# Low keys by DMA, projections inside the ranking stage, a prepare stage that only counts: a graph attention kernel on one core

## The edit

- `constants`: ACT, which did nothing there, fills `acc` by two activations with scale 0 and copies source and destination into `meta`; the POOL memset and two DVE copies go. DVE adds `neg_lo` (the low keys negated, f32) and `neg_row`.
- `prepare` only counts, in 13 rounds of 8 steps. In five of the 8 steps DVE makes `hot_lo` as before, each in a buffer of its own; in steps 1, 4 and 6 ACT makes it, as relu(1 - (iota - lo)^2), by 8 Square activations with `neg_lo` as bias and one Relu. DVE makes all `hot_hi`. Ahead of this the low keys are turned by PE and stored to DRAM as `lo_by_tile`.
- `rank`: DVE no longer makes `hot_lo`, and PE no longer turns it. ACT makes both forms two steps ahead (`lo_hots`): 8 Squares and a Relu for `hot_lo`, and one Square and one Relu of 1024 columns for `hot_lo_t`, from `lo_rows`, which SP loads by a DMA that spreads 2 KB over all partitions. The projections run here, one bucket for every two steps: `turn_x` on PE in even steps, `keep_x` on ACT and `project` on PE in odd ones, biases and the q parts on DVE (`queries`) and ACT (`part0`, `part1`), loads and stores on SP. SP's loads now wait for `table_ready`.
- `in_fours` keeps eight steps out of the loop instead of four at the end; a few semaphores of DVE are joined.

```diff
-            pool.memset(acc[:], 0.0)
...
+        @block.scalar
+        def _(act):
+            act.wait_ge(filled, 4)
+            for m in range(2):
+                act.activation(acc[:, m].rearrange("p b w -> p (b w)"), c["ones"][:, 0:1].broadcast_to([P, B * W]),
+                               ACT.Identity, scale=0.0)
...
+            act.copy(r["meta"][:, :, 0], src_c[:])
+            act.copy(r["meta"][:, :, 2], dst_c[:])
...
+            def square(k, i):
...
+                for t in range(G):
+                    ins = act.activation(off2[:, i, t, :], c["iota_r"][:], ACT.Square,
+                                         bias=r["neg_lo"][:, ds((R * k + v) * G + t, 1)])
+                ins.then_inc(squared, 1)
+
+            def hot(k, i):
+                act.wait_ge(squared, len(theirs) * k + i + 1)
+                if not first(k):
+                    act.wait_ge(hot_used, R * (k - 1) + theirs[i] + 1)
+                act.activation(hot_of[:, i], off2[:, i], ACT.Relu, bias=1.0, scale=-1.0).then_inc(hot_of_ready, 1)
...
+                if v in ours:
+                    dve.tensor_tensor(hot_lo[:, ours.index(v)], c["iota_g"][:], bcast(r["lo"][:, at], 1, P), ALU.is_equal)
+                dve.tensor_tensor(hot_hi[:, v], c["iota_g"][:, 0:BC, :], bcast(r["hi"][:, at], 1, BC), ALU.is_equal
+                                  ).then_inc(hot_ready, 1)
...
+            def turn_x(k, v):
+                b, i = bucket(k, v), v // 2
+                pe.wait_ge(x_in[i], 32 * (k + 1))
+                if not until(k, v, 2):
+                    pe.wait_ge(q_added, b)
+                pe.transpose(project_ps[:, 0:P], x_rows[:, i, :], c["ident"][:]).then_inc(x_turned, 1)
+
+            def project(k, v):
+                pe.wait_ge(x_kept, bucket(k, v) + 1)
+                pe.matmul(project_ps[:, P:P + 2 * D], x_t[:], c["w_kvq"][:, 0:2 * D], start=True, stop=True)
+                pe.matmul(project_ps[:, P + 2 * D:], x_t[:], c["w_kvq"][:, 2 * D:], start=True, stop=True).then_inc(projected, 1)
...
             def step(k, v):
-                if not last(k, v):
-                    turn_lo(*ahead(k, v))
                 count_up(k, v)
...
+            def lo_hots(k, v):
+
+                s, u = 4 * k + v, v % 2
+                if not until(k, v, 1):
+                    act.wait_ge(lo_kept, s)
+                for t in range(G):
+                    ins = act.activation(off2[:, t, :], c["iota_r"][:], ACT.Square, bias=r["neg_lo"][:, ds(s * G + t, 1)])
+                ins.then_inc(squared, 1)
+                act.wait_ge(lo_in[v], 16 * (k + 1))
+                act.activation(off2_t[:], lo_rows[:, v], ACT.Square, bias=c["neg_row"][:, 0:1]).then_inc(squared_t, 1)
+                act.wait_ge(squared, s + 1)
+                if not until(k, v, 2):
+                    act.wait_ge(next_ready, s - 1)
+                act.activation(hot_lo[:, u], off2[:], ACT.Relu, bias=1.0, scale=-1.0).then_inc(lo_ready, 1)
...
-                act.copy(hot_lo_t[:, v], turn_ps[:]).then_inc(lo_kept, 1)
+                act.activation(hot_lo_t[:, v], off2_t[:], ACT.Relu, bias=1.0, scale=-1.0).then_inc(lo_kept, 1)
...
-                if more:
-                    next_lo(*two)
```

More of the change, by code:

```diff
@@ L299, in in_pairs, with in_rounds, prepare @@
     step(steps // 2 - 1, 1)
[L302 to L323, removed]
+def in_rounds(eng, step, rounds, of):
+    for v in range(of):
+        step(0, v)
+    with eng.Fori(1, rounds) as k:
+        for v in range(of):
+            step(k, v)
+def prepare(nc, c, r, cnt, rec_dram, merge_dram, lo_dram):
+    R = 8
+    ours = [v for v in range(R) if v not in (1, 4, 6)]
+    theirs = [1, 4, 6]
+    first = lambda k: isinstance(k, int) and k == 0
     per = ROWS // P // G
     mper = B * P // P // 2
[L326 to L329, removed]
+    full, left = CI // P, CI % P
+    assert ROWS == P * per * G and B % 2 == 0 and SI % R == 0 and 0 < left
     with ExitStack() as ctx:
@@ L356, in _ @@
         def _(sp):
[L357 to L365, removed]
+            sp.wait_ge(lo_kept, 1)
+            sp.dma_start(lo_dram[0:full * P, :].rearrange("(j p) e -> p j e", p=P), lo_cols[:, 0:full, :]).then_inc(lo_out, 16)
+            sp.dma_start(lo_dram[full * P:CI, :], lo_cols[0:left, full, :]).then_inc(lo_out, 16)
+            sp.wait_ge(lo_out, 32)
         @block.gpsimd
         def _(pool):
-            pool.memset(x_rows[:], 0.0).then_inc(x_zeroed, 1)
             pool.memset(zerob[:], 0.0).then_inc(zeroed, 1)
@@ L518, in _ @@
+            in_rounds(dve, step, SI // R, R)
             dve.wait_ge(counted, 1)
@@ L592, in _, with in_fours @@
             mm.then_inc(summed, 1)
-def in_fours(eng, step, steps):
-    whole = (steps - 4) // 4
+def in_fours(eng, step, steps, spare=4):
+    whole = (steps - spare) // 4
     for k in range(2):
@@ L628, in rank @@
     last = lambda k, v: fixed(k) and 4 * k + v == SI - 1
+    bucket = lambda k, v: 2 * k + v // 2
+    among = lambda b: not isinstance(b, int) or 0 <= b < B
     with ExitStack() as ctx:
@@ L708, in _ @@
         def _(pe):
-            def turn_lo(k, v):
-                s = 4 * k + v
-                pe.wait_ge(hot_ready, s + 1)
-                if not until(k, v, 1):
-                    pe.wait_ge(lo_kept, s)
-                for t in range(G):
-                    mm = pe.transpose(turn_ps[:, t, :], hot_lo[:, v, t, :], c["identb"][:])
-                mm.then_inc(lo_turned, 1)
             def turn_edges(k, v):
@@ L797, in step @@
                     slots(*behind(k, v))
-            turn_lo(0, 0)
+                if among(bucket(k, v)):
+                    if v % 2 == 0:
+                        turn_x(k, v)
+                    else:
+                        project(k, v)
             turn_edges(0, 0)
-            in_fours(pe, step, SI)
+            in_fours(pe, step, SI, 8)
             slots((SI - 1) // 4, (SI - 1) % 4)
@@ L832, in step @@
                 act.copy(bias_t[:, u, :], bias_ps[0:GH, 0:P]).then_inc(bias_t_kept, 1)
+                if not (last(k, v) or last(*ahead(k, v))):
+                    lo_hots(*ahead(*ahead(k, v)))
+                if v % 2 == 1:
+                    b = bucket(k, v)
+                    if among(b):
+                        keep_x(k, v)
+                    if among(b - 1):
+                        part0(b - 1, (v // 2 + 1) % 2)
+                    if among(b - 2):
+                        part1(b - 2, v // 2)
             act.wait_ge(table_ready, 1)
-            keep_lo(0, 0)
+            lo_hots(0, 0)
+            lo_hots(0, 1)
             keep_edges(0, 0)
-            in_fours(act, step, SI)
+            in_fours(act, step, SI, 8)
         @block.vector
```

338 lines of the change are left out of this document (168 added, 170 removed).

## The program it belongs to

```python
q = (x @ q_w.T + q_b).reshape(n, HEADS, HEAD_DIM)
k = (x @ k_w.T + k_b).reshape(n, HEADS, HEAD_DIM)
v = (x @ v_w.T + v_b).reshape(n, HEADS, HEAD_DIM)
row, col = (edge_index[0], edge_index[1])          # row = src, col = dst
scores = jnp.einsum('ehd,ehd->eh', q[row], k[col]) / jnp.sqrt(jnp.float32(HEAD_DIM))
scores = scores + edge_emb @ eb_w.T + eb_b
seg_max = jax.ops.segment_max(scores, row, num_segments=n)
exp_scores = jnp.exp(scores - seg_max[row])
seg_sum = jax.ops.segment_sum(exp_scores, row, num_segments=n)
attn = exp_scores / (seg_sum[row] + 1e-10)
out = jax.ops.segment_sum(attn[..., None] * v[col], row, num_segments=n)
x = _layernorm(x + out.reshape(n, HIDDEN) @ out_w.T + out_b, axis=-1)
```

## Where the time went without the edit

| | us |
|---|---|
| median of 3 runs | 3056.15 (3055.05 to 3056.49) |
| the profiled execution | 3055.14 |
| its span | 3053.4 |
| constants (both blocks), 0 to 32.8 | 32.8 |
| prepare, 32.8 to 237 | 204.2 |
| tables, 237 to 246 | 9.0 |
| rank up to the first scatter, 246 to 268.7 | 22.7 |
| rank, scatters, 268.7 to 1536 | 1267.3 |
| start of attend, 1536 to 1545 | 9.0 |
| attend, gathers, 1545 to 2860 | 1315.0 |
| end of attend, merge, finish, 2860 to 3053 | 193.0 |

### Its profile

How to read it: one execution, slowest core, us unless ns; L and a number is a source line. 1 busy time by engine, 2 the same in 40 slices (tenths; PEclk the granted TensorE clock), 3 DMA queues, 4 the chain that set the end, 5 groups by cost and what they waited for, 6 DMA issues and landing times. The chain is left out here.

```text
span 3053.4 us, 57297 instructions
## 1 busy us (share of the span) xinstructions
PE 2136.3 (70%) x15474; PEld 1706.3 (56%) x15475; DVE 1764.5 (58%) x4796; ACT 1031.8 (34%) x2145; POOL 2417.5 (79%) x3553
## 2 busy tenths in 40 slices
PE   4888676766766676667148777888877878777514
PEld 4776555555555555555136666666666666666413
DVE  6776444444444444444126666767667667676675
ACT  0003222222222222222024554555555545555304
POOL 4224888888888888888878888888888888888474
PEclk9999877777777777777555566555566666666556
DMA  4113111111111111111023343333434434344423
GB/s 185 52 42 87 54 47 47 47 53 47 47 47 54 47 47 47 54 47 38 6 74 96 95 92 94 93 93 94 93 93 95 93 94 93 94 94 93 52 45 95
DMA packets 143804, 218.09 MB, mean 71 GB/s; under 512 B 40178, under 2 KB 100512, under 8 KB 143486
## 3 DMA queue, kind: packets, MB, share of 16 engines
q0 software_dynamic: 70528, 133.75, 18.8%
q1 hardware_dynamic: 60203, 74.08, 8.7%
q10 hardware_dynamic: 13018, 9.60, 1.2%
HBM read 188.81 MB, written 28.48 MB: 71 GB/s over the span
## 5 line engine op out<-in xcount | busy, mean ns | idle before, releaser
L1041 POOL DMA_INDIRECT attend_kv<-kv_rows,attend_rec x880 | 873.1, 992 | 146.9 <-issue 120.9
L699 POOL DMA_INDIRECT sorted_records<-rank_record,rank_row x832 | 845.3, 1016 | 166.1 <-issue 119.3
L1071 PE MATMUL attend_q_ps<-q,attend_hot_t 128*128 x2640 | 371.0, 269 | 174.7 <-DVE attend_prod L1258 168.4
L1103 PE MATMUL attend_sum_ps<-attend_wv,attend_hot 128*128 128x136 f32 x1760 | 428.9, 437 | 60.8 <-ACT attend_piece L1209 60.8
L1103 PEld LDWEIGHTS attend_sum_ps<-attend_wv,attend_hot 128*128 128x128 f32 x1760 | 400.4, 331 | 78.3 <-issue 78.0
L1071 PEld LDWEIGHTS attend_q_ps<-q,attend_hot_t 128*128 128x128 bf16 x2640 | 268.2, 102 | 274.4 <-issue 208.3
L869 DVE COPY rank_record<-meta 128x24 int32 (+1 forms) x104 | 20.0, 192 | 641.9 <-DMA sorted_records<-rank_record,rank_row 637.6
L1258 DVE TENSOR_TENSOR attend_prod<-attend_q_ps,attend_kv 128x512 f32<-128x512 f32 x220 | 142.2, 688 | 413.9 <-DMA attend_kv<-kv_rows,attend_rec 413.9
L1044 POOL MEMSET attend_pace<- 1x256 f32 x880 | 268.4, 305 | 35.3
L701 POOL MEMSET rank_pace<- 1x256 f32 x832 | 252.7, 304 | 33.5
L1186 ACT CAST attend_hot<-attend_hot_b 128x1024 f32<-128x1024 bf16 x110 | 222.4, 2022 | 94.8 <-DVE attend_hot_b L1315 94.8
(11 more groups left out here) (265 smaller groups left out, 4480.9 us busy)
## 6 DMA issues: line engine op xcount, KB each, us to landing
rank_edges<-in_edge_attr SPq DMA_DIRECT2D x103, 512.0 KB
attend_kv<-kv_rows,attend_rec POOLq DMA_INDIRECT x880
sorted_records<-rank_record,rank_row POOLq DMA_INDIRECT x832
sorted_records<-prepare_blank POOLq DMA_DIRECT2D x8, 888.0 KB, 12.0
attend_rec<-sorted_records SPq DMA_DIRECT2D x110, 64.0 KB
merge_rows<-prepare_zero POOLq DMA_DIRECT2D x2, 1800.0 KB, 24.3
kv_rows<-prepare_kv_out ACTq DMA_DIRECT2D x9, 320.0 KB
finish_add<-merge_rows SPq DMA_DIRECT2D x1, 2880.0 KB, 14.7
```

What stands on the lines that cost most here:

```text
L699: pool.indirect_dma_start(rec_dram[:, :], bass.IndirectOffsetOnAxis(ap=row[:, v, t:t + 1], axis=0), record[:, v, t, :], None).then_inc(sca ...
L1041: pool.indirect_dma_start(kv[:, v, t, :], None, kv_dram[:, :], bass.IndirectOffsetOnAxis(ap=rec[:, v, t, H + 2:H + 3], axis=0)).then_inc(k ...
L1071: mm = pe.matmul(q_ps[:, q, t, :], hot_t[:, u, 4 * q + t, :], q3[:, ds(bucket[4 * q + t], 1), part, :], start=(part == 0), stop=(part == 2))
L1103: mm = pe.matmul(sum_ps[:, bank, i * W:(i + 1) * W], hot[:, u, t, :], wv[:, v % 4, t, :], start=True, stop=True)
```

## Timing with the edit

The kernel now needs 3.9% less time.

| | before | after |
|---|---|---|
| median, us | 3056.32 (3055.05 to 3056.99, 4 runs) | 2937.86 (2936.79 to 2938.96, 4 runs) |
| the profiled execution; its span | 3055.14; 3053.4 | 2938.96; 2937.2 |
| both blocks of constants | 32.8 | 21.8 |
| prepare | 204.2 | 133.2 |
| tables | 9.0 | 9.0 |

The ratio is 0.9613, with a 95% interval of 0.9596 to 0.963: faster, by 118 us. The forecast was 2948, its range 2912 to 3030.

A forecast was written before the change was run, and what follows sets the result against it. POOL's DMA issues were taken to pace rank, PE and DVE in lockstep prepare, a POOL memset to hold the cast in constants. 3055.1 - 10 (constants) - 73 (prepare) + 5 (rank's head) - 29 (scatters) = 2948 us, range 2912 to 3030.

The forecast's parts named there:

- Constants: Both constants blocks: the cast gets fast, two copies fewer, two short instructions more; -10 us, range 0 to -11.
- The step: Constants: with the `acc` memset moved from POOL to ACT, DVE's cast falls from 10.55 us to 0.59.
- Prepare: Prepare stage: ACT becomes its longest engine, 127 us for 13 rounds; 131 instead of 204, -73 us.
- rival 4: Prepare gains less, PE bound at the lower clock or squares at 0.45: 2998 to 3008 us, chance 0.06.
- Rank's head: Rank up to the first scatter: two `lo_hots` ahead of the first `keep_edges`; 28 us instead of 22.7, +5.
- the walk: Rank, instruction by instruction: the head to the first scatter at 28 us; the chain's two steps in 22.05 us.
- Rank's scatters: Rank's 832 scatters: 11.9 us a step instead of 12.18, 1238 in all, -29 us.
- The mechanism: Rank: late scatters ran beside DVE's `rank_hot_lo` (L612), 79 of 83; with L612 gone they become punctual.
- the -34: Rank's scatters if only POOL bounds: 104 x 11.85 = 1232 us, a gain of 34.
- the chain: Rank: dependence over ACT and PE across two steps, 22.05 us against POOL's 23.6, margin 1.5.
- rival 3: Rank: late scatters stay late, 12.18 us a step, 1267 for the scatters; 2977 in all, chance 0.1.
- 1 and 2 (the chain binds): Rank: 1, chain binds moderately, 3010 us, chance 0.2; 2, PE at lower clock throughout, 3078, chance 0.08.

The follow-up runs named there:

- the first experiment: The kernel before, with ACT's two fills of `acc` and without POOL's memset: 3046.99 us against 3056.26, ratio 0.997.

## Afterwards

### Why the prediction was right, point by point

**Constants: -10 forecast, -11.0 measured.** The step held: the cast of the kernel after takes

```profile
5.34 0.59 DVE L214 CAST constants_srcf<-constants_src_c 128x832 f32<-128x832 int32 x1 [5.20 <-DMA constants_dst_c<-in_dst]
```

and the first experiment shows its cause alone. ACT's fills took 11.6 for the two (forecast 11.5), and the two copies behind them ended at 16.1, ahead of DVE at 18.3.

**Prepare: -73 forecast, -71.0 measured.** The price that had no row, a Square of 128 columns with a pointer bias, was set to 0.29. Timeline of ACT and PE near the end of prepare:

```profile
142.11 4.79 ACT L409 ACTIVATE prepare_off<-iota_r,neg_lo 128x128 bf16<-128x128 bf16 x16
...
146.79 1.07 ACT L417 ACTIVATE prepare_hot_of<-prepare_off 128x1024 bf16<-128x1024 bf16 x1
147.74 2.46 ACT L409 ACTIVATE prepare_off<-iota_r,neg_lo 128x128 bf16<-128x128 bf16 x8
...
147.91 0.93 PE L389 MATMUL prepare_cnt_ps<-prepare_hot_hi,prepare_hot_of 128*128 128x52 bf16 x8 [2.47 <-ACT prepare_hot_of L417]
```

Eight take 2.46 with 0.39 for the last, so (2.46 - 0.39) / 7 = 0.30 from start to start. PE waits for ACT as said, and stays at full clock (1.00 in the table by stage): the low clock behind rival 4 did not come. What I had not asked is whether three tiles are the right share; at the forecast's own prices, two gave 13 x 6.5 = 85 on ACT, under the 94 that PE needs.

**Rank's head: +5 forecast, +7.1 measured.** One `lo_hots` takes 5.3 us (5.4). The next row shows the second half of it in the first step, and the next two what came late:

```profile
169.76 1.15 ACT L804 ACTIVATE rank_off_t<-rank_lo_rows,neg_row 128x1024 bf16<-128x1024 bf16 x1 [1.39 <-DMA rank_lo_rows<-lo_by_tile]
...
180.17 3.38 PE L744 MATMUL rank_bias_ps<-rank_edges_t,w_eb 128*64 128x128 f32 x16
...
183.59 0.26 ACT L846 COPY rank_bias_t<-rank_bias_ps 64x128 f32<-64x128 f32 x1 [3.03 <-PE rank_bias_ps L744]
```

The stage begins at 164.0. The first low rows came at 5.8 (forecast 5), which put the second `lo_hots`'s end at 14.2 in the place of 13.3. Then the walk had left out the eight transposes of the next step's edges: PE waited for ACT to clear their buffer and only then ran them, ahead of the biases. The first `bias_t` came at 19.6 instead of 17.9, and the first scatter at 29.8 instead of 28. The granted clock between 180 and 184 us is 0.57, mostly the lower of its two levels (1.2 GHz), behind a stretch in which PE was busy 1.58 of 4 us; the first 16 bias matmuls took 3.38, the next step's 1.96.

**Rank's scatters: -29 forecast, -40 measured.** The mechanism was right, and the size of the term was off for two reasons. POOL's busy time in scatters fell from 845.3 to 802.4, by 42.9. Of this, the late ones (83 before, 8 after, 7 of those beside `rank_hot_hi`) give 35, as the -34 at which POOL alone would have bound. (The forecast said that no DVE instruction but L612 stands beside more than 4 of the 83; `rank_before` and two others stand beside 5, which changes nothing.) The other 7.5 are an effect I did not have: the median issue is 964 ns where it was 973, 9 ns for 832. One wait of 3.2 takes some back. And I had kept 5 us for the chain at the lower clock, which never bound.

The term that was mis-sized is the walk, by 2.2 us in two steps. ACT and PE around the projection:

```profile
911.50 0.24 ACT L827 COPY rank_x_t<-rank_project_ps 128x128 f32<-128x128 f32 x1
...
911.80 1.22 PE L772 MATMUL rank_project_ps<-w_kvq,rank_x_t 128*128 128x256 f32 x2 [4.86 <-ACT rank_x_t L827]
912.81 0.63 PE L773 MATMUL rank_project_ps<-w_kvq,rank_x_t 128*128 128x128 f32 x2
913.24 0.60 PE L714 MATMUL rank_next_ps<-rank_next_a,identb 128*128 128x468 bf16 x1
```

The projections after the wait take 913.24 - 911.80 = 1.44, not 2.8, although the granted clock of this stretch is 0.50 (1.2 GHz); `count_up` behind them takes 2.58, as forecast (2.55). So half the clock nearly doubles the bf16 `count_up` and hardly touches these f32 matmuls. It does slow other f32 work: the 8 transposes of the edges take 0.97 us at a granted clock of 1.00 and 1.84 at 0.50, and the biases above 1.96 and 3.38. To price the projection at twice its full-clock time was the step that failed, and it is 1.4 of the 2.2 us; the other 0.8 was not traced.

**The rule against the gain.** By the page "SBUF — State Buffer" of the Trainium skill, section "Who interferes with whom", a comparison with two SBUF inputs would not hold up these DMAs, and taking L612 away would have gained nothing (rival 3). The two probes decide it: a DVE comparison with two SBUF inputs held up 49 issues, by 0.61 us in the one shown, and a reduction of the same length with one input held up none. What the page infers, that such an instruction leaves the generation of descriptors alone, doesn't hold for these indirect DMAs.

**The rivals.** 1 and 2 (the chain binds): no; it is real, as the lengthened `lo_hots` shows, but POOL has 3 to 4 us of margin in two steps, not 1.5. 3 (late scatters stay): no, 8 of 83 are left. 4 (prepare gains less): no. The added loads and stores did not hurt: DMA is busy 27% in rank.

### What to carry to other kernels

When a stage is paced by one engine, read the spread of that engine's own instruction first: a maximum of 1.57 us over a median of 0.97 was worth 35 us, and the cause was an instruction of another engine that no semaphore ties to it. Overlap alone doesn't tell: half of the scatters beside L612 were punctual, and only the order of the two starts told them apart. A helper instruction that is issued 1712 times is a term of its own: the pace memset cost 0.21 us each, more than the whole change gained. In an in-order queue a short copy that another engine waits for belongs ahead of long work; hidden behind another bound, its place begins to count when that bound moves. And an engine's share of split work should come from the sum for each share: three tiles of eight cost 42 us against two, and one was 7 better still.

### What the runs showed of the hardware that I had not expected

- Whether a two-input DVE instruction delays an indirect issue depends on which of the two began first. A scatter that is under way when the probe of 1.21 us begins is punctual (77 of 77); one that begins with 0.187 us or more of it left is late by what is left, less 0.12 to 0.13 us (49 of 49). `rank_hot_hi` (0.59 us) does the same to 7 scatters in the kernel after and to 73 in the run with the longer `lo_hots`, where the cadence was another. The one scatter of that run that began within 0.04 us of `rank_hot_hi` was punctual.
- The f32 projection takes 0.43 us for each of its two matmuls of 256 columns at a granted clock of 1.00 (prepare before, 45.83) and 0.43 for the second of them at 0.50 (rank after, 911.80 above). Most other matmuls of these traces nearly double: f32 transposes of the edges start 109 ns apart at 1.00 and 213 at 0.50, and `count_up` in bf16 takes 1.4 and 2.58 us. I have no cause for the difference; it stays open.
- The median issue of a scatter fell from 973 to 964 ns, and stayed at 963 to 964 in every variant of the kernel after, with two-input probes or without. I have no cause for it; it stays open.
- POOL's memset of one partition takes 92 ns for 2 words, 145 for 64 and 304 for 256: about 0.8 ns a word above a fixed part of 90.
